# One expert tile taken ahead of the last batch's routing, in a fused attention and mixture-of-experts kernel

### What is the reference?

```python
x = x + _L0_xattn_ref(_layernorm(x, axis=-1), ctx_1024, ctx_1024)
x = x + _L0_ffn_ref(_layernorm(x, axis=-1), gate_w, gate_b, w1, w3, w2)
...
    logits = x @ gate_w + gate_b
    probs = jax.nn.softmax(logits, axis=-1)
    top_w, top_idx = jax.lax.top_k(probs, 2)
    top_w = top_w / jnp.sum(top_w, axis=-1, keepdims=True)
    combine = combine.at[jnp.arange(T)[:, None], top_idx].set(top_w)
    h = jax.nn.silu(jnp.einsum('td,edf->tef', x, w1)) * jnp.einsum('td,edf->tef', x, w3)
    out_e = jnp.einsum('tef,efd->ted', h, w2)
    out = jnp.einsum('ted,te->td', out_e, combine)
```

### What does the change do?

One tile, the first, is made out of the first two batches alone, since 1,024 rows on 8 experts always fill one; the four others of the five early ones come from three batches as before. A new function on DVE, `first_tile`, lists it in the last batch's first group; SP fetches its weights and rows for themselves, and the scatters' semaphore is split in three. On PE `turn_slots(0)` and `up(0)` stand right behind attention, in place of 16 products of `keep_clock`, and `down(0)` between `gate(LAST)` and `rank(LAST)`; `add_residual(1)` moves behind `rank(LAST)`, and of the two times 8 `keep_clock` products 4 are left. ACT and DVE get tile 0's work (`keep_slots(0)`, `silu_gate(0)`, `multiply(0)`, `result(0)`) in between, and ACT one more load of the Silu table during attention.

In batches 1 and 2 DVE does `mid_sums` and `weigh` behind `place_maxima` of the first group, not ahead of it, and ACT does `normalised` in the second group. In the last batch DVE does `weigh` and `give_places` of batch 2 ahead of `finish_heads` and `add_residual`, not behind them. `early_tiles` and `tiles_left` get some operations more, since they must leave out the tile already taken (`picks_used`).

```diff
+FIRST = 1
 LATER = SLOT_TILES - EARLY
+SCATTERS = (TPB * (BATCH - 2), TPB, TPB)
...
-        last_counts = banks[:, 6, SCORE_COLS:]
+        last_counts = banks[:, 3]
...
             sp.wait_ge(rows_ready, 1)
             load_up(0, up_row(0))
-            rows = [slots_row(t) for t in range(EARLY)]
-            up_rows = [up_row(t) for t in range(1, EARLY)]
-            sp.wait_ge(slots_out[0], 16 * TOP_K * SEEN // P)
-            load_slots(0, rows[0])
-            for t in range(1, EARLY):
-                load_up(t, up_rows[t - 1])
-                load_slots(t, rows[t])
+            row = slots_row(0)
+            sp.wait_ge(slots_out[0], 16 * TOP_K * SCATTERS[0])
+            load_slots(0, row)
             sp.wait_ge(rows_ready, 2)
+            load_up(FIRST, up_row(FIRST))
+            rows = [slots_row(t) for t in range(FIRST, EARLY)]
+            up_rows = [up_row(t) for t in range(FIRST + 1, EARLY)]
+            sp.wait_ge(slots_out[1], 16 * TOP_K * SCATTERS[1])
+            load_slots(FIRST, rows[0])
+            for t in range(FIRST + 1, EARLY):
+                load_up(t, up_rows[t - FIRST - 1])
+                load_slots(t, rows[t - FIRST])
+            sp.wait_ge(rows_ready, 3)
             load_up(EARLY, up_row(EARLY))
             rows = [slots_row(t) for t in range(EARLY, EARLY + 2)]
-            sp.wait_ge(slots_out[1], 16 * TOP_K * SEQ // P)
+            sp.wait_ge(slots_out[2], 16 * TOP_K * SCATTERS[2])
...
-                if t + 1 < SLOT_TILES:
+                if 0 < t < SLOT_TILES - 1:
                     turn_slots(t + 1)
...
+            turn_slots(0)
             add_residual(0)
-            keep_clock(16, banks[:, 3])
-            pe.wait_ge(pv_kept, after(2 * BATCH))
+            pe.wait_ge(ranks_kept, LAST)
+            up(0)
             pe.wait_ge(x_norm_ready, BATCH)
             turn_x(LAST, last_turn)
-            keep_clock(4, banks[:, 3])
+            keep_clock(4, banks[:, 1])
             pe.wait_ge(x_kept, BATCH)
             gate(LAST)
-            add_residual(1)
-            keep_clock(8, banks[:, 3])
+            pe.wait_ge(pv_kept, after(2 * BATCH))
+            pe.wait_ge(table_ready, 1)
+            pe.wait_ge(w_in, 16 * EXPERTS)
+            down(0)
             pe.wait_ge(chosen_ready, BATCH)
             rank(LAST)
-            keep_clock(8, banks[:, 3])
-            pe.wait_ge(ranks_kept, LAST)
-            turn_slots(0)
-            pe.wait_ge(table_ready, 1)
-            for t in range(SLOT_TILES + 1):
+            add_residual(1)
+            keep_clock(4, banks[:, 1])
+            turn_slots(FIRST)
+            pe.wait_ge(ranks_kept, BATCH)
+            pe.wait_ge(table_ready, 2)
+            for t in range(FIRST, SLOT_TILES + 1):
...
                         exponentials(g + 1, 0, n + 1)
                         if not last_one and g == 0:
                             queries_high(b + 1)
+                        if 0 < b < LAST and g == 1:
+                            normalised(b - 1)
                         exponentials(g + 1, 1, n + 1)
-                    if b and g == 0:
+                    if last_one and g == 0:
                         normalised(b - 1)
...
                     if last_one and g == 2:
                         gate_exponentials(LAST - 1)
+                        nc.scalar.activation(unused_silu[:, 0:1], nothing[:], ACT.Silu)
...
+            keep_slots(0)
+            silu_gate(0)
             keep_x(LAST, last_turn)
             copy_x(LAST)
             gate_exponentials(LAST)
...
-                        .then_inc(slots_out[t * P // SEEN], 16)
+                        .then_inc(slots_out[max(t // TPB - 1, 0)], 16)
...
+            def first_tile():
+
+                seen = place[:, LAST - 2, TPB]
+                link(nc.vector.tensor_tensor(begun_tile[:], seen, full[:, :, 0], ALU.is_ge))
+                link(nc.vector.scalar_tensor_tensor(first_key[:], tile_no[:, 0:EXPERTS],
+                                                    -float(EXPERTS), begun_tile[:], ALU.add,
+                                                    ALU.mult))
+                link(nc.vector.tensor_reduce(first_pick[:], first_key[:], AX.X, ALU.min))
+                nc.vector.tensor_scalar(tile_weights[:, 0:1], first_pick[:], float(EXPERTS),
+                                        float(FFN), ALU.add, ALU.mult).then_inc(table_ready, 1)
+                nc.vector.tensor_scalar(tile_row[:, 0:1], first_pick[:], float(EXPERTS),
+                                        float(TOKENS), ALU.add, ALU.mult).then_inc(rows_ready, 1)
+                link(nc.vector.tensor_scalar(picks[:, 0:EXPERTS], first_key[:],
+                                             first_pick[:, 0:1], None, ALU.is_equal))
...
             def early_tiles():

                 seen = place[:, LAST - 1, TPB]
-                nc.vector.tensor_scalar(first_row[:], tile_no, float(SLOTS), None, ALU.mult)
+                picks_used()
...
-                list_tiles(n_tiles, 0, EARLY, 1)
+                list_tiles(n_left, FIRST, EARLY - FIRST, 2)
...
-                    if b and g == 0:
+                    if last_one and g == 0:
                         dve.wait_ge(x_mid_ready, 2 * b)
                         mid_sums(b - 1)
-                    if b > 1 and g == 0:
                         weigh(b - 2)
...
                     if more[2]:
                         place_maxima((g + 2) % GROUPS, n + 3)
+                    if routes and g == 0:
+                        dve.wait_ge(x_mid_ready, 2 * b)
+                        mid_sums(b - 1)
+                        if b > 1:
+                            weigh(b - 2)
+                    if last_one and g == 0:
+                        first_tile()
...
                     if last_one and g == 2:
+                        weigh(LAST - 1)
+                        give_places(LAST - 1)
                         finish_heads(b, 0)
                         add_residual(b, 0)
-                        give_places(LAST - 1)
-                        weigh(LAST - 1)
                         early_tiles()
...
             last.then_inc(x_norm_ready, 1)
+            multiply(0)
             tiles_left()
             keep_logits(LAST)
             choose(LAST)
             give_places(LAST)
+            result(0)
             later_tiles()
```

More of the change, by code:

```diff
@@ L282, in build @@
         pads_in = sem("pads_in")
-        slots_out = [sem(f"slots_out{i}") for i in range(2)]
+        slots_out = [sem(f"slots_out{i}") for i in range(len(SCATTERS))]
         xs_in = [sem(f"xs_in{t}") for t in range(SLOT_TILES)]
@@ L929, in _ @@
             gate_exponentials(LAST)
-            nc.scalar.activation(unused_silu[:], nothing[:], ACT.Silu)
-            keep_slots(0)
-            for t in range(SLOT_TILES):
+            nc.scalar.activation(unused_silu[:, 1:2], nothing[:], ACT.Silu)
+            keep_slots(FIRST)
+            for t in range(FIRST, SLOT_TILES):
                 if t + 1 < SLOT_TILES:
@@ L1331, in list_tiles, with picks_used @@
                     .then_inc(rows_ready, 1)
-            def early_tiles():
-                seen = place[:, LAST - 1, TPB]
-                nc.vector.tensor_scalar(first_row[:], tile_no, float(SLOTS), None, ALU.mult)
-                link(nc.vector.tensor_tensor(over[:], seen.unsqueeze(2).broadcast_to(square), full,
-                                             ALU.is_ge))
-                link(nc.vector.tensor_reduce(n_tiles[:], over[:], AX.X, ALU.add))
-                link(nc.vector.tensor_scalar(step[:], n_tiles[:], -1.0, float(EXPERTS), ALU.mult,
-                                             ALU.add))
-                list_tiles(n_tiles, 0, EARLY, 1)
-            def tiles_left():
-                dve.wait_ge(rows_ready, 1)
-                link(nc.vector.tensor_tensor(n_left[:], n_tiles[:], n_up_to[:], ALU.subtract))
-                link(nc.vector.tensor_scalar(n_left[:], n_left[:], float(EARLY), 0.0, ALU.add,
-                                             ALU.max))
-                link(nc.vector.tensor_tensor(picks[:, 0:EXPERTS], n_left[:], n_tiles[:], ALU.min))
+            def first_tile():
[11 more added lines that the diff above has]
+                                             first_pick[:, 0:1], None, ALU.is_equal))
+            def picks_used():
                 nc.vector.tensor_scalar(first_row[:], tile_no, picks[:, 0:1], float(SLOTS),
@@ L1354, in tiles_left, with early_tiles @@
                                                     picks[:, 0:EXPERTS], ALU.add, ALU.subtract))
+            def early_tiles():
+                seen = place[:, LAST - 1, TPB]
+                picks_used()
+                link(nc.vector.tensor_tensor(over[:], seen.unsqueeze(2).broadcast_to(square), full,
+                                             ALU.is_ge))
+                link(nc.vector.tensor_reduce(n_tiles[:], over[:], AX.X, ALU.add))
+                link(nc.vector.tensor_tensor(n_left[:], n_tiles[:], picks[:, 0:EXPERTS],
```

(19 more changed lines are left out.)

12 lines of the change are left out of this document (6 added, 6 removed).

### Where does the old version spend its time?

One profiled execution on the slowest core, in us unless ns is written; L12 is line 12 of the kernel. 1 busy time (PEld: TensorE's weight loads), 2 busy tenths in 40 slices (PEclk: granted clock), 3 DMA queues, 4 the chain that ended last, 5 costly groups with the idle time before them and its releaser, 6 DMA issues.

```text
span 191.1 us, 4773 instructions
## 1 busy us (share of the span) xinstructions
PE 175.7 (92%) x1657; PEld 158.9 (83%) x1657; DVE 107.8 (56%) x382; ACT 67.9 (36%) x127; POOL 59.9 (31%) x85
## 2 busy tenths in 40 slices
PE   7797999998999969999999589999999999999970
PEld 7675888896888858889789358999999999999970
DVE  3889644657656876577748557434334334434525
ACT  2451643464343643525541063322321332332100
POOL 1655001046010386101542704632332333234300
PEclk9999999999999999999999957999999999999997
DMA  5310000399999999100110539828998999910154
GB/s 192 84 31 29 0 3 0 110 193 195 170 195 154 271 268 331 37 0 3 32 55 2 138 88 305 307 63 251 252 318 275 267 319 293 292 63 14 31 178 151
DMA packets 28696, 28.47 MB, mean 149 GB/s; under 512 B 2225, under 2 KB 24369, under 8 KB 28673
## 3 DMA queue, kind: packets, MB, share of 16 engines
q1 hardware_dynamic: 27344, 25.26, 52.7%
q0 software_dynamic: 1184, 2.45, 3.7%
q10 hardware_dynamic: 144, 0.46, 0.6%
HBM read 18.98 MB, written 8.78 MB: 145 GB/s over the span
## 4 chain that ended last, share of the span: by engine, by line
PE 69%; DVE 15%; DMA 5%; issue 5%; POOL 4%; ACT 0%; POOLq 0%; DVEq 0%
PE banks L707 20%; PE banks L750 9%; PE banks L539 7%; PE banks L473 6%; PE banks L541 5%; PE banks L543 5%; PE banks L499 5%; PE banks L466 3%; DVE neg_max L1155 3%; POOL slots L1007 2%; DMA results<-y,xs 2%; PE banks L550 2%; DMA y_all<-results 2%; DVE bn L1089 2%; POOL rstd L984 2%
## 5 line engine op out<-in xcount | busy, mean ns | idle before, releaser
L707 PE MATMUL banks<-xst,w_up 128*128 128x128 f32 x368 | 47.2, 275 | 0.5 <-ACT xst L920 0.5
L707 PEld LDWEIGHTS banks<-xst,w_up 128*128 128x128 f32 x368 | 44.6, 192 | 0.7 <-issue 0.7
L821 ACT ACTIVATE probs<-banks 128x768 f32<-128x768 f32 x32 | 25.7, 811 | 27.8 <-PE banks L506 27.7
L1433 DVE TENSOR_TENSOR hid<-silu,banks 128x512 f32<-128x512 f32 x23 | 15.8, 688 | 32.3 <-PE banks L707 30.6
L1063 POOL DMA_INDIRECT results<-y,xs x21 | 20.5, 978 | 37.6 <-DVE y L1439 37.6
L539 PE MATMUL banks<-v_nat,probs 128*128 128x128 f32 x128 | 26.3, 287 | 0.0
L1153 DVE TENSOR_REDUCE neg_max<-banks 128x2 f32<-128x256 f32 x32 | 13.5, 423 | 21.8 <-PE banks L491 21.7
L543 PE MATMUL banks<-v_nat,probs 128*128 128x128 f32 x128 | 24.8, 275 | 0.0
L541 PE MATMUL banks<-v_nat,probs 128*128 128x128 f32 x128 | 24.7, 275 | 0.0
L750 PE MATMUL banks<-w_down,hid 128*128 x184 | 24.4, 276 | 0.0
L750 PEld LDWEIGHTS banks<-w_down,hid 128*128 128x128 f32 x184 | 22.4, 192 | 0.2 <-issue 0.2
(11 more groups left out here) (137 smaller groups left out, 249.6 us busy)
## 6 DMA issues: line engine op xcount, KB each, us to landing
w_up<-in_up SPq DMA_DIRECT2D x23, 512.0 KB, 4.8
slots<-pads SPq DMA_DIRECT2D x8, 524.0 KB, 12.1
w_down<-in_L_ffn_w SPq DMA_DIRECT2D x8, 256.0 KB, 5.2
xs<-slots SPq DMA_DIRECT2D x23, 65.5 KB, 3.9
results<-zeros SPq DMA_DIRECT2D x1, 1024.0 KB, 10.6
y_all<-results SPq DMA_DIRECT2D x4, 256.0 KB, 3.6
k_in<-in_ctx SPq DMA_DIRECT2D x4, 128.0 KB, 3.0
token_no<-in_every_token SPq DMA_DIRECT2D x1, 512.0 KB, 6.6
```

What stands on the lines that cost most here:

```text
L707: last = nc.tensor.matmul(ps[:, j * P:(j + 1) * P], w_up[t % UP_BUFFERS][:, m * FFN + j * P:m * FFN + (j + 1) * P], xst[t % 2][:], start=T ...
L821: nc.scalar.activation(probs[g % 2][half][:], s2[half][:, :, 0:SCORE_COLS], ACT.Exp)\
L1433: nc.vector.tensor_tensor(hid[t % 2][:], silu[t % 2][:], u_ps[t % 2], ALU.mult)\
```

### How long did it take before?

| | |
|---|---|
| time, median of 3 runs | 192.76 us (192.47 to 193.02) |
| profiled execution: time, span | 192.87 us, 191.1 us |
| PE busy | 175.7 us, 92% of the span |
| DVE, ACT, POOL busy | 107.8, 67.9, 59.9 us |
| chain that ended last | PE 69%, DVE 15%, DMA 5%, issue 5%, POOL 4% |
| PE's granted clock, mean | 0.975 |

### What did the forecast say?

PE, busy 92% of the span, was taken to bound the kernel. Attention's 2.33 us plus 3.7 at tile 5 made 6.0 off 192.87, so 186.85; the median, 0.1 lower, gave 186.7, range 185.6 to 189.3.

### Did it help?

The edit saved 2.7% of the run time.

The changed kernel takes 187.8 us (median of four runs, 186.41 to 187.95) where the kernel before takes 192.78 (192.47 to 193.02, four runs on the same chip): a ratio of 0.973, 95% interval 0.969 to 0.977. The forecast was 186.7, the range 185.6 to 189.3. The profiled execution took 187.95 us for a span of 186.2, against 192.87 and 191.1: 4.9 us less where the sum said 6.0. It is the slowest of the four; the fastest, 186.41, has no profile.

What follows compares the result with a forecast made beforehand.

Steps and rivals of the forecast that it cites:

- Attention: Batches 1 and 2: with moments and weights behind the placing, PE's stops of 0.89 and 1.44 us go, 2.33 together.
- First tile's list and fetch: Last batch's first group: listing, about 1.1 us, hides in DVE's wait; tile 0's rows arrive four us before PE's turn.
- The last routing's chain: Hand-over, last batch's variance to places: scatters start 2.1 us earlier, counted without the 2.33 us of attention.
- three steps: Hand-over: inverse root freed from POOL, 0.4 us; clock staying at 2.4 GHz, 0.7; less PE work ahead of ranks, 1.0.
- The last scatter's landing: Batch 3's last scatter, begun at 118.6, lands after 4.0 us; 5.6 before; bounds 2.3 and 5.6.
- Tile 5: First tile needing the last batch: rows turned 3.7 us earlier, besides attention's 2.33; PE arrives 0.9 us ahead of them.
- Behind tile 5 nothing changes: From tile 5 to the kernel's end: no gain or loss, so the 6.0 us won by then is the whole gain.
- set the pace: Rival, chance 0.15: last scatter lands in 2.3 to 3.0 us, so tile 5 waits for PE; 185.8 us.
- that rival's half on the clock: Rival, chance 0.20, on hand-over: clock at half in the routing, last scatter still landing in 5.6 us; 189.2 us.
- The stop of batch 2: Rival, chance 0.08: PE's stops in attention remain because late normalised tokens hold `turn_x`; 189.1 us.
- `turn_slots(0)` never waited: Slower rival, chance 0.05: tile 0's rows landing after 106.8 delay the hand-over's chain; from 112.8, slower than before.

Runs made afterwards that it cites:

- rows_first: The changed kernel, but SP fetches tile 5's weights behind its rows instead of ahead of them: 187.19 us, ratio 0.975.
- attention_alone: The kernel before with only moments and weights behind the placing in batches 1 and 2 and normalised tokens in the second group: 190.13 us, ratio 0.990.
- no_tile_ahead: The changed kernel without the tile taken ahead: five early tiles in one list behind the routing, more filler to hold the clock: 189.61 us, ratio 0.988.
- rows_before_weights_held: The changed kernel with more hand-over filler, and rows fetched ahead of weights for tiles 1 to 6: 187.86 us, ratio 0.975.
- results_late: The changed kernel, but POOL scatters tile 0's results only when tile 3 has its own: 187.7 us, ratio 0.976.
- no_filler: The changed kernel without the two groups of four filler products in the hand-over: 187.91 us, ratio 0.977.

### Why was the prediction right, step by step?

**Attention.** Right: 2.19 of the 2.33 us, and the 0.17 us that the sum left to DVE ahead of the next maxima measured 0.20. `turn_x` was not late. The part alone gave 2.2 us. Its bound is nearer than I saw: POOL's conversion of the last context rows ended 0.9 us ahead of the head stack in the first profile (0.2 in rows_first), and where DMA was slower, the stop came back.

**First tile's list and fetch.** The cost was right, the margin was not. The prediction let batch 1's last scatter land in 2.3 us, as before, and put the rows of tile 0 four us ahead of PE. But tile 0's own weight fetch, which the change issues at 93.67, now runs beside that scatter, and it took 5.1 us; in the kernels without this fetch (before, attention_alone, no_tile_ahead) it took 2.3 to 2.4. (An instruction packet falls into it too, near 98 us. Into the scatter ahead of it, begun at 93.77, none falls, and that took 4.0 us instead of 2.3 to 2.4.) The scatter begun at 95.03, and SP's fetch of tile 0's rows behind it:

```profile
slots<-xm,place_i POOLq DMA_INDIRECT x1, 5.1
```

```profile
100.25 0.34 SPq L419 DMA_DIRECT2D xs<-slots  x1
```

The rows landed 1.8 us later, 1.5 us ahead of their turn at 103.51. That nothing was lost is in part luck.

**The last routing's chain.** Right: 2.18 us for 2.1. Its three steps are in the rows: the root released by DVE at 106.24, the clock at 1.00, no wait of DVE for the ranks. Counted without the 2.19 us, the root, the logits and the places come 0.49, 1.23 and 2.19 us earlier, so the steps brought 0.49, 0.74 and 0.96 for 0.4, 0.7 and 1.0.

**The last scatter's landing.** The mis-sized term: 5.2 us for 4.0. I had put it nearest to a scatter with one weight fetch beside it; it stayed near the 5.6 of before. rows_first and rows_before_weights_held landed it in at most 4.4 and in 3.9 us with tile 5's own weights behind it; what the rest of the way is made of stays open. This term is nearly all of the 1.1 us by which the sum was too high. The estimate from the Trainium skill ("DMA: Bandwidth & Descriptors", section "Anatomy of one DMA"), 2.2 us, is near what a results' scatter takes alone at the end (2.49), and far from this one.

**Tile 5.** The wait of about 0.9 us measured 1.14, and the rows' turn came 4.82 us earlier for 6.0. The sentence that most of tile 0's 2.78 us turns into a wait was wrong, by its own numbers too (0.9 is not most): no_tile_ahead puts what the tile brings at 2.5.

**Behind tile 5 nothing changes.** Right in sum (0.08 us), but by luck, since two terms that I didn't have cancel: the last results land 1.30 us faster, the read-back ends 1.22 us later, each with or without a packet of instructions in it.

**Rivals.** PE did not set the pace at tile 5 in the changed kernel; it did in rows_first, where the rows came sooner. The clock stayed up in the profiled execution, but fell in rows_first and results_late, which have the same hand-over, and tile 1's products began 1.4 and 1.8 us later there; tile 5 was turned no later, since its rows were what PE had waited for. So that rival's half on the clock is likelier than I had it and cost less than it said. The stop of batch 2 was back in the three profiles with slower DMA, by another cause than the one I named. `turn_slots(0)` never waited.

### What carries over to other kernels?

Where work runs ahead of a fetch, ask what the fetch shares its engines with: here the order of rows and weights mostly moved a wait of 1.2 to 2.1 us from tile to tile, with the same bytes to pass through DMA engines that were full (a share of 0.98 to 0.99 from 112 to 117 us). A fetch that is moved earlier can also slow what it then lands beside, as tile 0's weights did with batch 1's scatter. When a stop goes, look at once who arrives next at the same instruction and with what margin; 0.9 us of margin behind a queue of fills was enough in some profiles and not in others. And a difference of 1 us at the end of a kernel may be an instruction packet that changed its place, so compare the ends before an edit in the middle is credited.

### What did the runs show that I had not expected?

A 16 KB packet of instructions that falls into the last transfers goes with 0.9 to 1.3 us more, and 32 filler products more moved it by 8.4 us. The granted clock at the hand-over fell to 0.50 for 3.4 us in two profiles (110.4 and 110.3 us), where PE had waited 1.2 to 1.3 us for the tokens, and stayed at 1.00 in others with the same PE work and the same waits, down to no_filler, which has the least: what decides it is open. A scatter of 64 KB landed in 2.3 to 2.5 us where nothing was fetched beside it and in 3.3 to 5.3 beside one weight fetch; the last batch's last one took 3.9 to 5.6. Executions of two of the kernels fall into groups that lie 1.3 us or more apart (the changed kernel: 186.41 and 187.72 to 187.95; rows_before_weights_held: 186.0 to 186.06 and 187.86 to 187.98). Of each kernel one execution was profiled, so what parts them is not shown, and a difference of a microsecond between two profiles need not come from the edit.
